# Embedding inputs in two joined loads, the D term written by ScalarE, FFN weights clipped last in bf16

**Trace summary.** One profiled execution on the slowest core, in us unless ns is written; L12 is line 12 of the kernel. 1 busy time (PEld: TensorE's weight loads), 2 busy tenths in 40 slices (PEclk: granted clock), 3 DMA queues, 4 the chain that ended last, 5 costly groups with the idle time before them and its releaser, 6 DMA issues.

```text
span 113.7 us, 2041 instructions; the slowest of 8 cores (112.7 to 113.7 us)
## 1 busy us (share of the span) xinstructions
PE 101.5 (89%) x663; PEld 85.2 (75%) x663; DVE 70.8 (62%) x162; ACT 68.8 (60%) x177; POOL 62.6 (55%) x82
## 2 busy tenths in 40 slices
PE   6999979999999999999999699979999997728950
PEld 6998969998899999989874466864656876416930
DVE  0000300000777799992999979989999799684841
ACT  4022115115499999999999999999462221435550
POOL 7200100000330899999489997998999984126600
PEclk9999999999999999999999999999999999995898
DMA  2899999994000000000000000000000000000001
GB/s 74 196 279 238 302 380 327 327 331 184 6 0 0 3 0 9 0 0 0 0 3 0 0 6 0 0 0 0 0 0 6 0 0 3 0 0 3 0 28 46
DMA packets 2480, 7.82 MB, mean 69 GB/s; under 512 B 402, under 2 KB 710, under 8 KB 2342
## 3 DMA queue, kind: packets, MB, share of 16 engines
q1 hardware_dynamic: 2272, 7.62, 21.4%
q10 hardware_dynamic: 198, 0.08, 0.5%
HBM read 7.49 MB, written 0.21 MB: 68 GB/s over the span
## 4 chain that ended last, share of the span: by engine, by line
PE 43%; ACT 31%; DVE 15%; issue 4%; POOL 3%; DVEq 0%; ACTq 0%; POOLq 0%
ACT dec L593 21%; PE ps L853 8%; PE ps L914 7%; PE ps L869 6%; PE ps L889 4%; PE ps L926 4%; PE ps L1007 4%; PE ps L977 3%; DVE rings L750 3%; PE ps L1038 2%; ACT Cs L568 2%; POOL sm L435 2%; PE ps L865 1%; DVE st L665 1%; DVE sm L810 1%
## 5 line engine op out<-in xcount | busy, mean ns | idle before, releaser
L469 POOL TENSOR_TENSOR rings<-rings,Cs 128x408 f32<-128x408 f32 (+2 forms) x30 | 32.4, 1081 | 4.4 <-ACT Cs L568 3.1
L750 DVE TENSOR_TENSOR_SCAN rings<-dec,ps 128x408 f32<-128x408 f32 (+2 forms) x30 | 30.7, 1051 | 1.3 <-ACT dec L593 0.4
L593 ACT ACTIVATE dec<-dlt,A 128x96 f32<-128x96 f32 (+1 forms) x96 | 29.1, 401 | 0.0
L435 POOL TENSOR_TENSOR sm<-sm,mhalf 85x1 f32<-85x1 f32 (+1 forms) x12 | 7.2, 600 | 30.4 <-DVE sm L670 30.0
L977 PE MATMUL ps<-rings,ident 128*128 128x255 f32 (+3 forms) x84 | 19.2, 373 | 0.9 <-POOL rings L474 0.9
L914 PE MATMUL ps<-xinT,cw 128*128 128x96 f32 (+5 forms) x144 | 18.5, 288 | 0.1
L914 PEld LDWEIGHTS ps<-xinT,cw 128*128 128x128 f32 x144 | 18.0, 191 | 0.3 <-ACT xinT L542 0.3
L977 PEld LDWEIGHTS ps<-rings,ident 128*128 128x128 f32 x84 | 14.2, 189 | 3.7 <-POOL rings L474 1.0
L853 PE MATMUL ps<-ones 128*128 128x128 f32 x92 | 14.8, 334 | 1.1 <-POOL ones L419 1.1
L853 PEld LDWEIGHTS ps<-ones 128*128 128x128 f32 x92 | 14.6, 250 | 1.4 <-POOL ones L419 1.1
L1007 PE MATMUL ps<-cw 85*128 85x425 f32 (+1 forms) x30 | 13.0, 557 | 0.1
(11 more groups left out here) (111 smaller groups left out, 134.4 us busy)
## 6 DMA issues: line engine op xcount, KB each, us to landing
cw<-conv_w SPq DMA_DIRECT2D x4, 576.0 KB, 12.0
raw<-f_in SPq DMA_DIRECT2D x1, 1024.0 KB, 19.0
wdx<-w_dtx SPq DMA_DIRECT2D x1, 720.0 KB, 15.3
rings<-tok_w SPq DMA_DIRECT2D x2, 288.0 KB, 5.3
wi<-w_in SPq DMA_DIRECT2D x1, 576.0 KB, 10.9
row<-rows SPq DMA_DIRECT2D x1, 544.0 KB, 17.1
xp<-x SPq DMA_DIRECT2D x1, 510.0 KB, 14.2
raw<-f_out SPq DMA_DIRECT2D x1, 384.0 KB, 19.3
```

The source lines that it names most:

```text
L435: pool.tensor_tensor(number(t, to), number(t, var), mhalf[0:M[t]], ALU.pow).then_inc(S[taken], 1)
L469: pool.tensor_tensor(h, h, flat(Cs[t][:, s0:s0 + ns, :]), ALU.mult).then_inc(S["c_weighed"], 1)
L593: last = act.activation(to, src, ACT.Exp, scale=A[:, c, s:s + 1])
L750: dve.tensor_tensor_scan(ring[k % RING][:, 0:n], flat(dec[g][:, c, TILES_OF[g].index(t), s0:s0 + ns, :]), w, 0.0, ALU.mult, ALU.add).then_ ...
```

**Old kernel.**

| what | value |
|---|---|
| time, median of 3 runs | 115.34 us (115.22 to 115.5) |
| the profiled execution | 115.5 us, its span on the slowest core 113.7 us |
| TensorE / VectorE / ScalarE / GpSimd busy | 101.5 / 70.8 / 68.8 / 62.6 us |
| granted TensorE clock, mean of the cores | 0.962 to 0.982 |
| chain that ended last, by engine | PE 43%, ACT 31%, DVE 15%, issue 4%, POOL 3% |

**Computes.**

```python
h = embed(x)                                   # 16x16 patches @ conv_w + position, class token ahead
x_inner, z = split(layernorm(h) @ W_in)        # 192 -> 384 + 384
x_conv = silu(conv1d(x_inner, conv_w, taps=4) + conv_b)
Bm, Cm = split(x_conv @ W_x);  delta = softplus(x_conv @ W_dt + b_dt)
h_t = exp(delta * A) * h_t-1 + (delta * x_conv) * B_t      # 16 states, 17 steps
y   = sum_s(h_t * C_t) + D * x_conv
h   = h + layernorm(y * silu(z) @ W_out) * gamma + beta
# FFN: activations scaled to 127 levels by their row's maximum, weights to -1, 0, 1:
weight_quant(w) = clip(round(w / mean|w|), -1, 1) * mean|w|
up, gate = split(bitlinear(layernorm(h), w_in)); out = h + bitlinear(silu(gate) * up, w_out)
```

**Modification.**

- The first group's patches and the token weights come in two loads (`in0`, `in1`) where three stood; the other loads are in another order.
- The D term was a product of `xc` with diagonal matrices, summed by TensorE in float32. Now TensorE clears the bank with one bf16 matmul of zeros, and ScalarE writes D * xc into it; the diagonals are gone.
- The FFN weights were clipped by GpSimd in float32 ahead of rounding. Now they are rounded first and clipped last, by VectorE, in bf16.
- The epsilon under each root is added by GpSimd, where VectorE folded it into an instruction of its own; the two scales of the FFN are worked out from the reciprocal of the maximum, with one VectorE instruction less in the second.
- Group (1, 1) is no longer added in pairs, and the order on every engine is new.

```diff
-PAIRED = {(0, 0), (0, 1), (0, 3), (1, 1), (2, 0)}
+PAIRED = {(0, 1), (0, 3), (2, 0), (0, 0)}
...
-SP_ORDER = ['x0', 'tok0', 'tok1', 'tap1', 'wi', 'tap2', 'tap0', 'tap3', 'x1', 'dtx', 'rows', 'raw1', 'wo', 'raw2']
+SP_ORDER = ['in0', 'in1', 'tap1', 'wi', 'tap2', 'tap0', 'tap3', 'x1', 'raw1', 'dtx', 'raw2', 'wo', 'rows']
 PE_BEFORE = {
-    0: [("warm", 25, 0, 3), ("emb", 0, 0, 2), ("warm", 8, 0, 1), ("turnx", 0, 0, 3), ("xin", 0, 0, 7),
-        ("warm", 2, 0, 4), ("conv", 0, 0, 7), ("conv", 0, 1, 7), ("conv", 0, 2, 7), ("conv", 0, 3, 1),
...
+    0: [("warm", 23, 0, 7), ("emb", 0, 0, 3), ("warm", 10, 0, 1), ("turnx", 0, 0, 0), ("xin", 0, 0, 2),
+        ("z", 0, 0, 3), ("conv", 0, 0, 0), ("conv", 0, 1, 0), ("conv", 0, 2, 0), ("conv", 0, 3, 2),
...
-    len(UNITS): [("up", 0, 0, 3), ("dterm", 2, 0, 7), ("out", 1, 0, 6), ("sum", 7, 0, 7), ("sum", 8, 0, 7),
-        ("sum", 9, 0, 7), ("sum", 10, 0, 7), ("out", 2, 0, 6), ("turn1", 1, 0, 1), ("gate", 1, 0, 0),
-        ("turn2", 0, 0, 3), ("up", 1, 0, 6), ("ffn2", 0, 0, 1), ("turn1", 2, 0, 3), ("gate", 2, 0, 3),
-        ("up", 2, 0, 0), ("warm", 11, 0, 7), ("turn2", 1, 0, 5), ("turn2", 2, 0, 4), ("ffn2", 1, 0, 3),
-        ("ffn2", 2, 0, 0)],
+    len(UNITS): [("turn1", 0, 0, 1), ("sum", 7, 0, 7), ("gate", 0, 0, 4), ("up", 0, 0, 0), ("sum", 8, 0, 7),
+        ("sum", 9, 0, 7), ("sum", 10, 0, 7), ("out", 2, 0, 5), ("turn1", 1, 0, 2), ("gate", 1, 0, 1),
+        ("up", 1, 0, 1), ("warm", 12, 0, 7), ("turn1", 2, 0, 4), ("gate", 2, 0, 1), ("up", 2, 0, 6),
+        ("warm", 11, 0, 7), ("turn2", 0, 0, 4), ("warm", 3, 0, 7), ("turn2", 1, 0, 4), ("ffn2", 0, 0, 6),
+        ("turn2", 2, 0, 2), ("ffn2", 1, 0, 7), ("ffn2", 2, 0, 4)],
...
 DVE_BEFORE = {
...
-    25: [("first_scales", 0)],
-    28: [("scan_out", 1)],
-    len(UNITS): [("ffn_gate", 0), ("second_mean", 0), ("weigh", 0), ("out_moments", 1), ("ffn_amax", 0),
-        ("second_scales", 0), ("out_normal", 1), ("scan_out", 2), ("first_scales", 1), ("out_moments", 2),
-        ("out_normal", 2), ("first_scales", 2), ("ffn_gate", 1), ("second_mean", 1), ("ffn_amax", 1),
-        ("ffn_gate", 2), ("second_scales", 1), ("second_mean", 2), ("ffn_amax", 2), ("second_scales", 2),
...
+    22: [("weight_clip", 0)],
+    26: [("scan_out", 1)],
+    28: [("first_scales", 0), ("out_moments", 1), ("weight_clip", 1), ("weight_clip", 2)],
+    len(UNITS): [("ffn_gate", 0), ("out_normal", 1), ("weigh", 0), ("scan_out", 2), ("first_scales", 1),
+        ("out_moments", 2), ("out_normal", 2), ("ffn_gate", 1), ("first_scales", 2), ("ffn_amax", 0),
+        ("second_scales", 0), ("ffn_amax", 1), ("ffn_gate", 2), ("second_scales", 1), ("ffn_amax", 2),
+        ("second_scales", 2), ("final", 0), ("final", 1), ("final", 2)],
...
 POOL_BEFORE = {
...
-    1: [("ws_inverse", 0), ("weight_clip", 0)],
-    4: [("weight_clip", 1)],
-    8: [("weight_clip", 2)],
...
-    28: [("root_2", 0)],
-    29: [("root_a", 1)],
...
+    26: [("root_a", 1)],
+    len(UNITS): [("root_f", 1), ("root_a", 2), ("root_f", 2), ("root_2", 0), ("weigh", 1), ("root_2", 1), ("weigh", 2),
+        ("root_2", 2)],
...
-            def root(t, given, taken, var, to):
+            def root(t, given, taken, var, eps, to):
 
                 pool.wait_ge(S[given], t + 1)
+                own.then(pool.tensor_scalar(number(t, var), number(t, var), eps, None, ALU.add))
                 pool.tensor_tensor(number(t, to), number(t, var), mhalf[0:M[t]], ALU.pow).then_inc(S[taken], 1)
...
-            for c in range(IC):
-                last = act.activation(diag[:, c, :], ident[:], ACT.Copy, scale=vec[:, V_D + c:V_D + c + 1])
...
+            def d_term(t):
+
+                b = PLAN["y", t, 0][0]
+                act.wait_ge(S["y_zeroed"], t + 1)
+                for p in range(len(PARTS[OF[t]])):
+                    freed(act, "conv", OF[t], p)
+                for c in range(IC):
+                    last = act.activation(bank(b, M[t], P, c * M[t]), xc[:, c, TCOL[t]], ACT.Copy,
+                                          scale=vec[:, V_D + c:V_D + c + 1])
+                last.then_inc(S["d_added"], 1)
...
+            def weight_clip(n):
+
+                f = pieces[n][1]
+                dve.wait_ge(S["f_levelled"], n + 1)
+                dve.tensor_scalar(f, f, 1.0, -1.0, ALU.min, ALU.max).then_inc(S["f_ready"], 1)
...
-                for c in range(IC):
-                    pe.matmul(bank(b, M[t], P, c * M[t]), diag[:, c, :], xc[:, c, TCOL[t]], start=(c == 0), stop=False)
+                pe.wait_ge(S["nothing_set"], 1)
+                pe.matmul(bank(b, IC * M[t]), nothing[:], some[:, 0:IC * M[t]], start=True, stop=False).then_inc(
+                    S["y_zeroed"], 1)
```

More of the change, by code:

```diff
@@ new lines @@
+    12: [("w", 12, 0, 6), ("wsum", 0, 0, 1)],
+    13: [("w", 13, 0, 5)],
+    14: [("w", 14, 0, 3)],
+    15: [("w", 15, 0, 0), ("selC", 1, 1, 4)],
+    16: [("w", 16, 0, 5), ("sum", 3, 0, 7), ("bT", 2, 0, 6), ("turnu", 2, 0, 3), ("out", 0, 0, 2),
+        ("selC", 1, 2, 0)],
+    17: [("w", 17, 0, 5), ("selC", 2, 0, 4), ("dterm", 1, 0, 7)],
+    18: [("w", 18, 0, 6), ("selC", 2, 1, 2), ("selB", 1, 2, 0), ("sum", 4, 0, 7), ("sum", 5, 0, 7),
+        ("selC", 2, 2, 4)],
+    19: [("w", 19, 0, 5)],
@@ new lines @@
+    20: [("w", 20, 0, 6)],
+    21: [("w", 21, 0, 1)],
+    22: [("w", 22, 0, 5)],
+    23: [("w", 23, 0, 0)],
+    24: [("w", 24, 0, 1)],
+    25: [("w", 25, 0, 2), ("sum", 6, 0, 7)],
+    26: [("w", 26, 0, 1)],
+    27: [("w", 27, 0, 2), ("dterm", 2, 0, 7)],
+    28: [("w", 28, 0, 6), ("out", 1, 0, 4)],
+    29: [("w", 29, 0, 2)],
+    len(UNITS): [("turn1", 0, 0, 1), ("sum", 7, 0, 7), ("gate", 0, 0, 4), ("up", 0, 0, 0), ("sum", 8, 0, 7),
+        ("sum", 9, 0, 7), ("sum", 10, 0, 7), ("out", 2, 0, 5), ("turn1", 1, 0, 2), ("gate", 1, 0, 1),
[3 rows of a table added]
@@ L202, with weighed @@
-    len(UNITS): [("root_f", 1), ("add_beta", 2), ("root_a", 2), ("root_f", 2), ("weigh", 1), ("root_2", 1),
-        ("weigh", 2), ("root_2", 2)],
-}
+    16: [("root_a", 0)],
+    18: [("widen_b", 2), ("root_f", 0)],
+    26: [("root_a", 1)],
+    len(UNITS): [("root_f", 1), ("root_a", 2), ("root_f", 2), ("root_2", 0), ("weigh", 1), ("root_2", 1), ("weigh", 2),
+        ("root_2", 2)],
+}
+def weighed(k, by_dve):
+    return sum((j in DVE_WEIGHED) == by_dve for j in range(k + 1))
 def with_units(at, unit):
@@ L271, in then, with vit_block @@
         self.eng.wait_ge(self.sem, self.n)
-def vit_block(nc, xs, tok_w, kinds, onehot, vecs, w_in, conv_w, w_dtx, w_out, f_in, f_out, rows, out):
+def vit_block(nc, first, x1, kinds, onehot, vecs, w_in, conv_w, w_dtx, w_out, f_in, f_out, rows, out):
     ctx = ExitStack()
@@ L281, in sem @@
             return ctx.enter_context(nc.semaphore(name))
-        xp = [sb(f"xp{g}", [P, KP, N[g]]) for g in range(NG)]
+        xp1 = sb("xp1", [P, KP, N[1]])
         rings = sb("rings", [P, RING * BANK])
         ring = [rings[:, r * BANK:(r + 1) * BANK] for r in range(RING)]
-        tw = rings[:, (RING - 3) * BANK:(RING - 3) * BANK + KP * HID].rearrange("p (k n) -> p k n", k=KP)
+        half = KP // 2
+        head = rings[:, (RING - 4) * BANK:(RING - 4) * BANK + KP * (N[0] + HID)].rearrange("p (h n) -> p h n", h=2)
         kind = sb("kind", [KINDS, HID])
@@ L500, in _ @@
             stage = {"weigh": weigh, "widen_b": widen_b, "weigh_state": weigh_state, "root_x": root_x, "root_a": root_a, "root_f": root_f,
-                     "root_2": root_2, "ws_inverse": ws_inverse, "weight_clip": weight_clip, "add_beta": add_beta}
-            for name, *which in with_units(POOL_BEFORE, lambda k: [("weigh_state", k)]):
+                     "root_2": root_2, "add_beta": add_beta}
+            for name, *which in with_units(POOL_BEFORE, lambda k: [] if k in DVE_WEIGHED else [("weigh_state", k)]):
                 stage[name](*which)
@@ L522, in _ @@
             act.wait_ge(S["vec_loaded"], 16)
-            act.wait_ge(S["ident_built"], 1)
             own.then(act.activation(flat(A[:]), vec[:, V_A:V_A + IC * STATE], ACT.Exp))
-            act.activation(flat(A[:]), flat(A[:]), ACT.Copy, scale=-1.0)
-            for c in range(IC):
-                last = act.activation(diag[:, c, :], ident[:], ACT.Copy, scale=vec[:, V_D + c:V_D + c + 1])
-            last.then_inc(S["consts_made"], 1)
+            own.then(act.activation(flat(A[:]), flat(A[:]), ACT.Copy, scale=-1.0))
             def keep_embedding(t):
@@ L659, in _, with moments @@
             dve.memset(wsum[:, 3:4], 0.0).then_inc(S["wsum_zeroed"], 1)
-            def moments(t, src, mean, scale, eps, place):
+            def moments(t, src, mean, place, taken=None):
                 stats = st[t][0:M[t], 6 * place:6 * place + 6]
-                if place:
+                if taken:
+                    dve.bn_stats(stats, src).then_inc(S[taken], 1)
+                    dve.wait_ge(S[taken], t + 1)
+                else:
                     own.then(dve.bn_stats(stats, src))
-                else:
```

(40 more changed lines are left out.)

247 lines of the change are left out of this document (109 added, 138 removed), and 4 rows, old and new, of the table PE_BEFORE.

**Estimate beforehand.** It took the end of the recurrence as the bound: GpSimd weighing the last unit until 93.63 us, then a serial string. It summed 115.3 - 2.7 + 0.3 to about 113.0 and said 113.1 us, range 111.7 to 114.9.

**Effect.** Slower: a run takes 0.56% more time than it did.

| | before | after |
|---|---|---|
| time, median (lowest to highest), 18 executions each | 115.31 us (115.18 to 115.58) | 119.63 us (115.58 to 121.94) |
| ratio | 1 | 1.0056, 95% interval 1.0037 to 1.0075 |
| span of a core, typical | 113.3 us | 112.2 us |
| time less the longest span | 1.69 to 1.81 us | 1.95 to 3.31 us |

The change made the kernel slower. The ratio is taken over the six of the 18 executions in which all cores held their clock; in the other twelve one or two single cores fell to a clock of 0.953 to 0.970 in the mean, where the others had 0.990 to 1.000, and the time was 119.1 to 121.9 us, which never happened in these 18 of before, so I follow it as a second cost and keep it out of the ratio.

What follows compares the result with a forecast made beforehand.

Steps and rivals of the forecast that it cites:

- The 2.7 us of GpSimd: End of the recurrence: three pair additions fewer (1.9 us) and tile 0's root moved (0.85 us) make GpSimd's last unit earlier.
- VectorE taken as even: Scan stage: three clips, tile 1's moments and a later first scan balance a shrinking 2.15 us wait before group 1's deltas.
- The rival named: VectorE's clips cost 3.4 us as on GpSimd and wait for ScalarE, last scan later: 116.0 us; chance of slower 0.09.
- The tail: Last FFN product gains about 0.6 us from warm matmuls; the gate product ahead of the last first scale gives it back.

**Why the prediction was wrong.**

It forecast 113.1 us, faster with a chance of 0.85. The kernel became slower, by 0.56%, in the executions in which no clock fell.

**The main cause** is the end of the program, which the prediction never looked at. The change makes TensorE's program 28 instructions longer (1,490 for 1,462), and a further 16-KB block of instructions is then fetched 1.9 to 3.0 us behind the last store, on four of the five cores whose records have it. In the undisturbed executions the time is 2.5 us longer than the longest span in the mean, for 1.7 before: 0.8 us lost, against 0.1 us by which the longest span itself fell. That is the loss of 0.6 us (0.56% of 115.3), up to rounding. Seven useless matmuls of ones behind the last product, which give the old kernel the new length, took it from 115.39 to 116.15 us (ratio 1.0071, 1.0046 to 1.0097), with the spans as they were. Ten such matmuls at the end of the new one, with its input in three loads, make that fetch earlier: 115.0 us for 115.97. In the three profiled executions in which it cost time, the execution's time is the moment at which the block has landed on the last core, less 0.30 to 0.31 us (121.28 and 120.98, 116.48 and 116.17, 115.34 and 115.03 us). By what step the program's end waits for the block isn't recorded.

The Trainium skill, page "Runtime: NRT & Kernel Launch", section "Instruction fetch mechanics", says that the instruction memory is refilled in blocks of 16 KiB on a DMA queue of the sequencer's own, and that the cost of crossing such a boundary is mostly hidden. The trace agrees on the blocks (16 KB each, on a queue marked instruction), and the chain of waits names none of the five inside the span. For the one behind the last store the measurement differs: no work of the program is left there to hide it, and it cost 0.8 us.

**The 2.7 us of GpSimd failed** (the step: its work near the end falls by three pair additions, 1.9 us, and one root, 0.85 us, and the end comes sooner by as much, less 0.3 for the additions of epsilon). On a core with equal spans in both kernels the last unit was weighed until 92.36 before and 92.40 after, with the embedding 0.42 us later: 0.4 us gained at most. Three things were wrong in it. The pair additions took 0.54 us each and not the 0.63 of the mean over all sizes, and they stood at 69 to 73 us, not near the end; in that stretch (67 to 78 us) a root and two epsilons came in, GpSimd's work fell by 0.7 us only (9.88 to 9.14), and it idled for as much, mostly behind scans, so that it left the stretch no sooner (0.15 us, as it had entered it). The root of tile 0 did leave the last units, but the epsilon of tile 1 came in with 0.71 us, where 0.3 was taken for all of them; between 78 us and the last unit GpSimd's work fell from 13.23 to 13.06 us. The mistake was to subtract an engine's work from its end without asking whether its input would be there, and to price instructions by a group's mean without looking where they stand. (The sum itself, 115.3 - 2.7 + 0.3, gives 112.9 and not 113.0.)

**VectorE taken as even failed too, but it cost nothing at the end.** Its last scans began at 86.95 us for 84.83, since three clips and the moments of tile 1 stood ahead of them. The first scan of all was 2.5 us late (37.20 for 34.68), but little of that was left: the last scan of the first group began at 49.86 for 48.99, and the first of the second group at 56.96 for 56.73, as the wait ahead of its deltas shrank from 2.13 to 1.49 us. The late last scans held nothing up: they were over at 88.91, and the last of them was weighed from 91.31. Its scans did cost earlier, in the 0.8 us for which GpSimd waited for them at 75 to 77 us. The rival named, clips as dear as on GpSimd, did not happen: 0.39 us each in bf16, for 1.12.

**The tail came out even, as forecast.** The step was: more matmuls of ones speed up the last FFN product by 0.6 us, and the gated product put ahead of the last first scale gives that back. Its four matmuls took 1.03 us for 1.90 (0.9 gained, the granted clock there 1.00 for 0.50), and started 0.56 us later, behind that gated product (0.69 us) and an epsilon of 0.44 us which the step did not name; the last tile's gated product, which follows, began at 103.62 for 103.61. From the last tile's output to the end of the span it is 18.5 us for 18.7.

**The start was left out.** The joined loads were in the diff and in no term. They brought little of the shorter start (the embedding at 8.38 us for 9.18 in the mean). In the profiled executions of all kernels its mean over the cores is 8.87 to 9.20 us with 50 passes of ones and three loads, 8.90 with 50 and the joined loads, 8.59 to 8.78 with 46 passes and three loads, 8.35 and 8.50 with 46 and the joined loads: the four passes fewer brought about 0.4 us, the joining 0.1 to 0.3. But they put the first 576-KB load level with the 45.5-KB load of constants, which then landed at 8.1 to 13.2 us for 7.2 to 8.7. TensorE idled 1.1 us on one core and 2.55 us on another, the granted clock of the first was 0.69 of full in the mean of the 15 us from 17 us on (at half from 18 to 24 us), and such cores took 4.5 to 7 us longer, in twelve of 18 executions. With the three loads put back no clock fell in eight executions; with ten more matmuls of ones in that place, and the constants as late, none fell in four. With the joined loads alone put into the old kernel cores at 115.0 to 117.4 us appeared in half of ten. Even where no clock fell the joining cost something: the longest span was 113.5 us in the mean with the joined loads and 112.9 with three; why isn't traced. Rare slow cores occur without them: in four of the 19 executions of the old kernel in the last comparison (a core at 114.9 to 116.9 us), one in ten with the old kernel and waits at its end, one in ten with three loads and ones at the end.

The Trainium skill, page "DMA: Bandwidth & Descriptors", section "Queues, rings and completion order", says that a transfer's semaphore increment lands only after every earlier write of the same DMA engine, across its queues. The landings agree with it: the small load is on another queue than the large one, and still lands the later the earlier the large one is issued. No run isolates that rule.

Without both costs, with three loads and the fetch pulled forward, the change is worth 0.3 to 0.6% (115.0 us, ratio 0.994, 0.990 to 0.9979, against 17 executions of the old kernel of which two had a core at 114.9 and 115.0 us; without these two the means give 0.9966), and not the 2% forecast.

**What to carry to other kernels.**

Hold the time against the span: if the gap between them grows, the loss is behind the last recorded instruction, and no row of the chain of waits can show it. Look for a block of instructions that is fetched behind the last store, and if there is one, shorten the program or let the engine run ahead of it. Work taken from an engine is worth something only until its input comes later than its own end, so for each instruction removed, read where it stands, what it took there, and who ends the wait at that place. When a load is joined or moved, see which small load now stands level with a large one, and who idles for it.

**What the hardware showed that I had not expected.**

- The gap between time and longest span is constant to 0.1 us in a given program (1.69 to 1.81 us in all executions of the kernel before), and grows to as much as 3.3 us when the last block of instructions is fetched late. It cost nothing where the block had landed on all recorded cores by 2.0 us behind the longest span (115.46 and 113.47 us, a gap of 1.69); later than that, the time was that landing less 0.30 to 0.31 us, in three executions.
- 56 satisfied waits at the end of TensorE's program cost 0.2% (ratio 1.0019), and with 80 the span ended 2.4 us behind the last store's transfer instead of 0.7.
- A load of 45.5 KB issued level with one of 576 KB, on another queue, landed up to 5 us later than when it was issued 0.4 us ahead of it (core 5: 13.15 us for 8.09). Putting it first on its queue only handed the lateness to the next small load.
- One idle gap of 1 to 2.6 us of TensorE at 14 us was followed by a fall of the clock on those cores alone, on core 3 to 0.69 in the mean of 17 to 32 us, while core 0, which had its constants at 9.93 us, ran them at 1.00. Idle gaps of 1.12 to 1.36 us at 8 to 10 us, ahead of the embedding, were followed by no fall on three cores (clock 0.993 to 1.000), a gap of 1.80 us there by one on a fourth.
- A clip of 128 by 1,024 took 0.42 us on VectorE in bf16, and 1.19 us on GpSimd in float32.
- A transfer of 16 KB of instructions took 0.9 to 1.4 us.
